# Graph network of four layers: batch 1's GAT moved under layer 0, layer-norm scale and shift moved to VectorE, new step lists

## The diff under test

1. Batch 1's GAT, up to the copies of its transposed weights, is put among the front's steps of the last level of the last chunk; only `gat_pv0:1` and `gat_pv1:1` stay at the head of the fill. The semaphores used are allocated early, and one of the two barriers between front and layers goes.
2. Scale and shift of n1, n2, n3 go from GpSimd (two 128x512 passes) to VectorE: `(x - mean) * scale` ahead of the reciprocal root, then `x * rstd + shift`, each over four tiles.
3. `load_ffn` is split into `load_xr` and `load_x3`.
4. All lists of steps are new; `att_rv` and `ffn_final` have lost their "+" on VectorE, so `FILL` becomes 5.

```diff
@@ build
         build_front(nc, k)
-        nc.all_engine_barrier()
         nc.clear_and_free_semaphores(list(sems.values()))
         nc.all_engine_barrier()
@@ front, GpSimd, after edge_lo(0)
+            gat["gat_rstd"](1)
+            for t in range(NT):
+                gat[f"gat_low{t}"](1)
@@ front, ScalarE, with_layers
+                elif (lev, t) == (2, 1):
+                    gat["gat_hT"](1)
                 elif (lev, t) == (2, 2):
+                    gat["gat_wh_out0"](1)
+                    gat["gat_wh_out1"](1)
                     edge["edge_exp"](0)
                 elif (lev, t) == (2, 3):
+                    gat["gat_exp0"](1)
+                    gat["gat_exp1"](1)
                     edge["edge_yT"](0)
+                    gat["gat_exp2"](1)
+                    gat["gat_exp3"](1)
+                    for q in range(NT):
+                        gat[f"gat_eT{q}"](1)
@@ front, VectorE, with_layers
                 elif (lev, t) == (2, 0):
+                    gat["gat_stats"](1)
+                    gat["gat_aggr"](1)
                     edge["edge_z"](0)
+                    gat["gat_apply"](1)
                     edge["edge_lc"](0)
                 elif (lev, t) == (2, 1):
...
                     edge["edge_le"](0)
+                    for q in range(NT):
+                        gat[f"gat_scores{q}"](1)
+                    gat["gat_row1"](1)
+                    gat["gat_row2"](1)
+                    gat["gat_row3"](1)
                 elif (lev, t) == (2, 2):
+                    gat["gat_max0"](1)
+                    gat["gat_max1"](1)
                     edge["edge_rden"](0)
                     edge["edge_attn"](0)
                     edge["edge_u"](0)
+                    gat["gat_max2"](1)
+                    gat["gat_max3"](1)
@@ front, TensorE, with_layers
                 elif (lev, t, half) == (2, 1, 1):
+                    gat["gat_turn"](1)
...
+                elif (lev, t, half) == (2, 2, 0):
+                    gat["gat_wh"](1)
                 elif (lev, t, half) == (2, 2, 1):
                     edge["edge_v"](0)
+                    gat["gat_s2"](1)
...
                 elif (lev, t, half) == (2, 3, 1):
                     edge["edge_scatter"](0)
+                    gat["gat_eturn0"](1)
+                    gat["gat_eturn1"](1)
                     edge["edge_out"](0)
+                    gat["gat_eturn2"](1)
+                    gat["gat_eturn3"](1)
@@ layers
-        def affine_g(pool, tag, n, x, g):
-            ready(pool, tag + "_normed", n, NT, NT)
-            nc.gpsimd.tensor_tensor(x[:], x[:], row4(g), ALU.mult)...
-        def affine_b(pool, tag, n, x, b):
-            ready(pool, tag + "_aff", n, 1, 2)
-            nc.gpsimd.tensor_tensor(x[:], x[:], row4(b), ALU.add)...
+        def ln_gain(dve, tag, n, x, g):
+            mv = ln_mem[tag][1]
+            ready(dve, tag + "_aggr", n, NT, NT)
+            for t in range(NT):
+                nc.vector.scalar_tensor_tensor(x[:, t, :], x[:, t, :], mv[:, t, 0:1], row[g], ALU.subtract,
+                                               ALU.mult).then_inc(sem(tag + "_gain"), 1)
+        def ln_shift(dve, tag, n, x, b):
+            rs = ln_mem[tag][2]
+            ready(dve, tag + "_gain", n, NT, NT)
+            ready(dve, tag + "_rs", n)
+            for t in range(NT):
+                nc.vector.scalar_tensor_tensor(x[:, t, :], x[:, t, :], rs[:, 1, t:t + 1], row[b], ALU.mult,
+                                               ALU.add).then_inc(sem(tag + "_aff"), 1)
...
             def n2_aggr(n):
                 ln_aggr(dve, "n2", n)
+                ln_gain(dve, "n2", n, y2, "g2")
 
             def n2_apply(n):
-                ln_apply(dve, "n2", n, y2, y2)
+                ln_shift(dve, "n2", n, y2, "be2")
```

More of the change, by code:

```diff
@@ L45, in need @@
     eng.wait_ge(sem, value)
+LIVE_ON = """
+    waits_passed edge_h edge_aggr edge_vareps edge_rs edge_bias edge_hhi edge_gathered edge_hlo edge_outed edge_hg
+    edge_x edge_lcol edge_xz edge_le edge_exp edge_scattered edge_yT gat_done edge_stat edge_z edge_lb edge_max
+    edge_lc edge_den edge_rden edge_attn edge_v edge_u x3_stored cheb_h edge_done ffn_y3 gat_loaded gat_aggr
+    gat_vareps gat_rs gat_small gat_exp gat_low gat_turned gat_s2 gat_hT gat_wh gat_pv gat_whs gat_max gat_eturn
+    gat_eT gat_stat gat_normed gat_T gat_rinv
+""".split()
 class Shared(dict):
@@ L71, in kept_sem @@
             return kept[name]
+        for name in LIVE_ON + [f"l0_stored{t}" for t in range(NT)]:
+            kept_sem(name)
         bank = [ctx.enter_context(nc.psum_tensor(f"bank{i}", [P, 512], F32)) for i in range(8)]
@@ L1574 @@
         n1_stats n1_aggr n1_apply cheb_x1 cheb_qlow cheb_klow cheb_apply cheb_hi cheb_xpT cheb_x1T cheb_qsplit
-        cheb_ksplit cheb_vout cheb_rstd n1_rstd n1_g n1_b cheb_res stack0 stack2 stack1 stack3 store_v
+        cheb_ksplit cheb_vout cheb_rstd n1_rstd cheb_res stack0 stack2 stack1 stack3 store_v
     """.split(),
@@ L1589 @@
         ffn_wo ffn_turn ffn_up0 ffn_up1 ffn_down0 ffn_down1 att_scale ffn_y2 n2_stats n2_aggr n2_apply ffn_y3
-        n3_stats n3_aggr n3_apply ffn_final ffn_x2T ffn_gelu0 ffn_gelu1 ffn_res n2_rstd n2_g n2_b ffn_b2 n3_rstd
-        n3_g n3_b load_ffn store_out
+        n3_stats n3_aggr n3_apply ffn_final ffn_x2T ffn_gelu0 ffn_gelu1 ffn_res n2_rstd ffn_b2 n3_rstd
+        load_xr load_x3 store_out
     """.split(),
@@ L1603 @@
-        edge_den att_turn10 att_score13 gat_pv0 att_turn11 att_score14 edge_scatter att_turn12 att_score15 edge_out
-        att_turn13 gat_pv1 att_turn14 cheb_v
+        att_score0 att_score1 att_turn15+ att_rows+ att_pv0+ att_pv1+ att_score2 att_turn0 att_score3 cheb_prop0
+        ffn_wo att_turn1 att_score4 cheb_prop1 cheb_g gat_turn att_turn2 att_score5 gat_wh ffn_turn att_turn3 gat_s2
+        ffn_up0 att_score6 ffn_up1 att_turn4 ffn_down0 att_score7 ffn_down1 att_turn5 att_score8 cheb_x1turn att_turn6
@@ L1605 @@
+        edge_gather0 edge_gather1 att_score9 cheb_q edge_x gat_eturn0 att_turn7 att_score10 edge_lcol att_turn8
+        edge_lb0 gat_eturn1 edge_lb1 att_score11 cheb_k att_turn9 gat_eturn2 att_score12 gat_eturn3 edge_v att_turn10
+        att_score13 edge_den gat_pv0 att_turn11 att_score14 edge_scatter att_turn12 att_score15 edge_out att_turn13
+        gat_pv1 att_turn14 cheb_v
     """.split(),
     "DVE": """
-        cheb_stats cheb_aggr gat_x2a+ gat_x2b+ att_rv+ ffn_final+ edge_stats att_mask0 edge_aggr att_mask1 cheb_lo
@@ L1608 @@
[L1608 to L1612, removed]
+        cheb_stats cheb_aggr gat_x2a+ gat_x2b+ edge_stats att_mask0 edge_aggr att_mask1 cheb_lo gat_stats gat_aggr
@@ new lines @@
+        att_mask2 att_scale att_mask3 gat_apply ffn_y2 n2_stats att_mask4 n2_aggr cheb_y n2_apply n1_stats att_mask5
+        n1_aggr gat_scores0 gat_scores1 att_mask6 gat_scores2 gat_scores3 n1_apply gat_row1 att_mask7 gat_row2 cheb_x1
+        gat_row3 ffn_y3 att_mask8 gat_max0 gat_max1 att_mask9 gat_max2 edge_z gat_max3 edge_lc att_mask10 cheb_qlow
+        edge_max0 edge_max1 att_mask11 edge_max2 edge_max3 edge_le n3_stats gat_rinv att_mask12 cheb_klow edge_rden
+        edge_attn att_mask13 edge_u n3_aggr att_mask14 n3_apply att_mask15 ffn_final edge_x3 att_rv
@@ L1613 @@
     """.split(),
     "ACT": """
[L1615 to L1619, removed]
+        cheb_apply cheb_hi att_spread+ att_exp0 att_exp1 att_exp2 att_copy0 att_exp3 edge_apply cheb_xpT att_copy1
@@ L1620 @@
+        att_exp4 gat_hT att_copy2 edge_hi gat_wh_out0 gat_wh_out1 ffn_x2T att_exp5 att_copy3 ffn_gelu0 ffn_gelu1
+        att_exp6 att_copy4 att_exp7 att_copy5 cheb_x1T att_exp8 att_copy6 gat_exp0 edge_hg gat_exp1 edge_xz att_exp9
+        att_copy7 cheb_qsplit gat_exp2 att_exp10 att_copy8 gat_exp3 gat_eT0 gat_eT1 att_exp11 att_copy9 cheb_ksplit
+        edge_exp gat_eT2 gat_eT3 att_exp12 att_copy10 att_exp13 att_copy11 att_exp14 edge_yT att_copy12 att_exp15
         att_copy13 att_copy14 cheb_vout att_copy15
@@ L1622 @@
     "POOL": """
-        cheb_rstd edge_rstd ffn_res gat_rstd edge_lo n2_rstd n2_g n2_b n1_rstd ffn_b2 n1_g n1_b gat_low0 gat_low1
-        gat_low2 gat_low3 n3_rstd n3_g n3_b
+        cheb_rstd edge_rstd ffn_res gat_rstd n2_rstd n1_rstd ffn_b2 edge_lo gat_low0 gat_low1 gat_low2 gat_low3
+        n3_rstd
     """.split(),
     "SP": """
-        load_x store_out+ load_ffn edge_store+ stack1+ stack3+ store_v+ load_v cheb_res stack0 stack2
+        load_xr load_x3 load_x stack1+ stack3+ store_v+ load_v cheb_res stack0 stack2 edge_store store_out
     """.split(),
@@ L1637 @@
[L1637 to L1646, removed]
@@ L1652 @@
[L1652 to L1655, removed]
-        edge_den:4 gat_eturn3:5 att_turn11:2 att_score14:2 edge_scatter:4 gat_pv0:5 att_turn12:2 att_score15:2
@@ L1657 @@
-        edge_out:4 att_turn13:2 gat_pv1:5 att_turn14:2
+        gat_pv0:1 gat_pv1:1 cheb_prop0:0 cheb_prop1:0 cheb_g:0 edge_gather0:1 edge_gather1:1 gat_turn:2 edge_x:1
```

(168 more changed lines are left out.)

110 lines of the change are left out of this document (removed).

## What the kernel has to compute

```python
h = relu(layernorm(x)); x = x + L0(h, adj)   # 8 Euler steps of a graph ODE
h = relu(layernorm(x)); x = x + L1(h, adj)   # graph attention (GAT)
h = relu(layernorm(x)); x = x + L2(h, adj)   # attention over 256 listed edges
h = relu(layernorm(x)); x = x + L3(h, adj)   # Chebyshev step, 4-head masked attention, FFN

def L1(h, adj):
    Wh = h @ W; s1 = Wh @ a1; s2 = Wh @ a2
    e = leaky_relu(s1[:, :, None] + s2[:, None, :], 0.2)
    return softmax(where(adj == 0, -inf, e)) @ Wh

def L3(x, L, adj):
    h = (L_norm @ x) @ Wc + bc
    x1 = relu(layernorm(h) * g1 + be1) + x          # norm "n1"
    q, k, v = x1 @ Wq, x1 @ Wk, x1 @ Wv             # 4 heads of 32
    o = softmax(where(adj > 0, q @ k.T / sqrt(32), -1e9)) @ v
    x2 = layernorm(x1 + o @ Wo + bo) * g2 + be2     # norm "n2"
    m = gelu(x2 @ W1 + b1) @ W2 + b2
    return layernorm(x2 + m) * g3 + be3             # norm "n3"
```

## Where the time went without the edit

| what | value |
|---|---|
| median of 3 runs | 1269.61 us (1267.79 to 1270.14) |
| the profiled execution's own time | 1273.02 us |
| its span, mean granted TensorE clock | 1271.2 us, 0.962 |
| busy over the span: TensorE matmul, VectorE, ScalarE, GpSimd | 1137.6, 789.9, 762.7, 460.2 us |
| granted clock 440 to 450, 450 to 470, 470 to 480 us | 0.90, 0.50, 0.56 |
| granted clock 850 to 900 us | 1.00 |
| GAT passes of GpSimd (L414), four a block | 44 from 620 to 1120 us |

### Profiler output for the unedited kernel

How to read it: one execution, slowest core, us unless ns; L and a number is a source line. 1 busy time by engine, 2 the same in 40 slices (tenths; PEclk the granted TensorE clock), 3 DMA queues, 4 the chain that set the end, 5 groups by cost and what they waited for, 6 DMA issues and landing times. The chain is left out here.

```text
span 1271.2 us, 23213 instructions
## 1 busy us (share of the span) xinstructions
PE 1137.6 (89%) x7501; PEld 897.4 (71%) x7501; DVE 789.9 (62%) x2834; ACT 762.7 (60%) x1628; POOL 460.2 (36%) x572
## 2 busy tenths in 40 slices
PE   7889999999999947799999999999999999999773
PEld 4568879889879835677677677677677767766542
DVE  5543213223345436678888888878888888877642
ACT  4314224334113122689878878978878878877771
POOL 3204006003051023334644554554553563552323
PEclk9899999999999957999999999999999999999986
DMA  5010120120200100332342341342342243243320
GB/s 123 17 51 9 34 67 1 40 61 1 75 1 4 31 18 27 104 85 69 92 113 62 100 116 51 105 115 58 90 116 72 77 116 90 59 108 98 99 56 24
DMA packets 123808, 83.65 MB, mean 66 GB/s; under 512 B 13280, under 2 KB 106848, under 8 KB 123744
## 3 DMA queue, kind: packets, MB, share of 16 engines
q1 hardware_dynamic: 123680, 82.82, 24.0%
...
## 5 line engine op out<-in xcount | busy, mean ns | idle before, releaser
L2034 ACT ACTIVATE att_Es<-att_Ts,att_small 128x512 f32<-128x512 f32 x256 | 185.3, 724 | 45.9 <-DVE att_small L2103 44.1
L2103 DVE CUSTOM_DVE_ANT_0 att_Ts<-bank,mask_att 128x512 f32<-128x512 f32 x256 | 174.5, 683 | 54.1 <-PE bank L2179 51.1
L2225 PE MATMUL bank<-ident,att_Es 128*128 128x128 f32 x1024 | 159.4, 279 | 26.9 <-ACT att_PTs L2040 26.3
L2225 PEld LDWEIGHTS bank<-ident,att_Es 128*128 128x128 f32 x1024 | 122.3, 143 | 71.6 <-ACT att_PTs L2040 51.6
L2040 ACT COPY att_PTs<-bank 128x512 f32<-128x512 f32 x256 | 148.3, 579 | 36.7 <-PE bank L2225 35.6
L2179 PE MATMUL bank<-K_parts,Q_parts 128*128 128x512 f32 x256 | 121.8, 485 | 3.8 <-DMA K_parts<-k_lo 3.8
L712 POOL TENSOR_SCALAR l_rs<-l_mv 128x4 f32<-128x4 f32 x16 | 6.8, 425 | 231.1 <-DVE l_mv L935 230.8
L1381 PE MATMUL bank<-G,x0T 128*128 128x128 f32 x384 | 74.8, 276 | 0.7 <-DVE U2T L944 0.6
L414 POOL TENSOR_SCALAR gat_Vs<-gat_Ts,gat_small 128x512 f32<-128x512 f32 x64 | 58.2, 925 | 47.0 <-DVE gat_small L480 47.0
L951 DVE TENSOR_TENSOR P_row<-bank,l_bias 128x512 f32<-128x512 f32 x32 | 22.1, 691 | 83.9 <-PE bank L1391 65.8
L1381 PE MATMUL bank<-G,U1T 128*128 128x128 f32 x384 | 74.2, 275 | 0.0
...
## 6 DMA issues: line engine op xcount, KB each, us to landing
Q_parts<-q_hi SPq DMA_DIRECT2D x128, 64.0 KB, 2.0
Q_parts<-q_lo SPq DMA_DIRECT2D x128, 64.0 KB, 2.0
K_parts<-k_hi SPq DMA_DIRECT2D x128, 64.0 KB, 2.0
K_parts<-k_lo SPq DMA_DIRECT2D x128, 64.0 KB, 2.0
...
```

The costliest lines, as they stand in the source:

```text
L2034: nc.scalar.activation(att_E[:, j % RING_E, :], att_T[:, j % RING_T, :], ACT.Exp, scale=-1.0, bias=att_small[:, 0, j:j + 1], accum_out=att ...
L2103: nc.vector.tensor_tensor_reduce(att_T[:, j % RING_T, :], [c0, c1][j % 2][:], k.mask_att[:, j % NT, :], -QK_SCALE, HUGE, ALU.add, ALU.min, ...
L2225: mm = nc.tensor.transpose(c2[:, cols(s)], att_E[:, i % RING_E, cols(s)], k.ident[:])
```

## Forecast, written ahead of the run

TensorE was taken to set the loop's pace, while dependent steps bound the junction. From 1269.6 us, 15 at the junction, 5 at the end and 2.5 at the start came off, with the loop at zero: 1247 us, range 1236 to 1258.

## Timing with the edit

New time over old: 0.9835, so faster.

The changed kernel took 1248.37 us in the median of 4 runs (1245.46 to 1252.58) against 1269.88 us before, a ratio of 0.9835 with a 95% interval of 0.981 to 0.9859. The change of 21.5 us was forecast as 22.6. In a second set of runs it took 1252.44 us (6 runs) against 1269.75 (11 runs), ratio 0.9858 (0.9833 to 0.9884), 17.3 us.

What follows compares the result with a forecast made beforehand.

Steps and rivals of the forecast that it cites:

- that term: Junction between front and layers: batch 0's Chebyshev statistics start about 17 us earlier, of which 15 us are kept.
- earlier start: Batch 0's Chebyshev statistics on VectorE, at the junction: from 468.94 to about 452, 17 us earlier.
- extra TensorE work: Batch 1's GAT under layer 0's last products: about 5 us more on TensorE, partly exposed; 15 of 17 us kept.
- The barrier: Between front and layers: one barrier goes, counted within the junction's 17 us without its own price.
- The ends: Scale and shift on VectorE: about 2.5 us per norm, 5 at the end and about 2.5 at the start.
- the start's chain: Block 0's chain at the start: scale and shift on VectorE save about 2.5 us.
- the middle: The loop: shorter norm chains and new lists against fuller VectorE, counted zero, give or take 6 us over the run.
- VectorE as pace-setter: Rival in the loop: each of 15 blocks takes 1.8 us longer, eating 27 us, about 1274; slower overall given 0.04.
- the work added: VectorE in the loop: 12 more tile passes of about 0.29 us, 3.5 us a block.
- block of 45.5 us: Loop block length before: VectorE busy 38.6 us of it, going to about 42, over 90%, still under TensorE.
- the junction: Between front and layers, where a chain of small dependent steps runs alone: the change saves 15 us there.

## Afterwards

### Why the prediction was right in its sum and wrong in one step

The prediction gave 1247 us with a range of 1236 to 1258; measured were 1248.4 and, in a second set of runs, 1252.4. The kernel before took 1269.9 and 1269.8 beside them.

**Main cause: batch 1's graph attention left the gap between the two parts of the kernel.** Before, it ran there alone, as a chain of small dependent steps from 451.2 us to about 473, and batch 0's next stage stood behind it. With that move alone, and one barrier less, the kernel took 1251.1 and 1250.9 us (17.1 and 18.8 us less than before); with only the attention put back into the gap of the changed kernel it took 1264.5, 3.7 us less than before, of which the barrier's share is about 2. So the move with the barrier gives all of the gain that can be told from noise.

**The size of that term.** It was forecast as 15 us: 17 us of earlier start, less 2 for extra TensorE work. The next stage's start came 15.8 us earlier in the whole change and 15.4 in the move alone, so this step held. Not forecast was that the stretch behind the gap got shorter too, and ran at a higher granted clock. Before, TensorE was busy 6.56 of 21.90 us in the gap at a granted clock of 0.52, between its 1.2 and 2.4 GHz levels almost wholly at the lower one, and the next stretch, up to the first attention tile, took 43.9 us at 0.73. With the move alone that stretch took 36.9 us at 0.86, TensorE busy 28.2 us of it instead of 33.0. The Trainium skill, in "TensorE: Matmul & The Clock Gate", section "What's actually happening", says that the clock is throttled by default and that activity releases it; the trace agrees, since the clock stood at 0.52 in the stretch where TensorE was mostly idle. How much of the 7 us is clock and how much is order was not separated. The clock alone doesn't decide it: with the norms on VectorE under the old lists the same stretch took 38.2 us at 0.91.

The barrier had no price of its own in the forecast, it was part of the 17 us. With the attention put back, VectorE sat idle 1.43 us before its next step instead of 3.64: 2.2 us.

**The ends.** Scale and shift on VectorE were to save 2.5 us in the start's chain and 5 us at the end. The end held. From FFN's transposes to the end of the program, a piece in which of the norms only the third lies, it is 21.0 us in both kernels with the norms on GpSimd under the old and the new lists (the kernel before, and the changed one with only the norms put back), and 18.6 and 18.5 in the two with the norms on VectorE: 2.4 for a forecast 2.5. From the last attention tile to the end the move alone took 40.5 us and the changed kernel 35.6 (38.9 and 32.4 in a second pair, where the last product of 16 matmuls took 2.06 us at a granted clock of 1.00 in the changed kernel and 3.80 at 0.50 in the move alone, so 1.7 us of that is clock). The start held only with the new lists. From the Chebyshev statistics to the first attention tile the norms' move took 34.9 us down to 32.3 under the new lists, but 36.9 up to 38.2 under the old.

**The step that failed: these 7.5 us were added to the sum and the middle was counted as zero.** The forecast said of the loop: "The shorter norm chains and new lists may win a few tenths a block, the fuller VectorE may lose as much" and counted zero, give or take 6 us; that was the wrong balance. In the profiles of the move alone and of the changed kernel, the start gained 5.0 us (490.4 to 485.4), the stretch from batch 0's to batch 5's first tile lost 13.3 (232.0 to 245.3), the eight blocks after it lost 5.3 (46.5 to 47.1 us each), and the drain (batch 13's first tile to the last tile) and the end behind it won 4.2 and 4.9. In those two runs this adds up to 4.5 us lost. A second pair of profiles shows the same pattern: 4.7 gained, 12.0 and 3.3 lost, 4.0 and 6.5 won, in sum 0.1 us lost. In the medians norms and lists together are nothing that can be measured: each beside its own runs of the kernel before, the whole change gained 21.5 us and the move alone 17.1, and in the pair that ran together 17.3 and 18.8. Which part of the shorter, reordered fill costs the 13.3 us was not tried.

**VectorE as pace-setter, the rival named in the forecast, is real, and the new lists hold it off.** The forecast priced it at 1.8 us a block and 1274 us. With the norms on VectorE and the old lists the kernel took 1290.8 us, 49.7 us a block against 46.5; ScalarE's exponentials waited 43.1 us for the mask passes in 400 us, against 15.5. The price per block, 3.2 us, is close to the work added, forecast as 3.5 us: VectorE's busy time per block is 39.3 us in the move alone (338.05 of 400 us, times 46.5) and 42.8 with the old lists (344.86 of 400, times 49.7). In the changed kernel it is 42.0 (356.53 of 400, times 47.1). So VectorE has little room for a step in the wrong place. With the new lists a block costs 0.4 to 0.7 us more than in the move alone. The forecast's block of 45.5 us was itself short: it counted the blocks that fall in a window, and by the starts of the attention tiles the same trace has 46.7.

So the sum came out near partly by luck, as two errors partly cancel: the junction was worth 17 to 19 us instead of 15, and the norms and lists nothing that can be measured instead of 7.5.
